# Another order of the exponential units in a transformer layer's attention

## What was changed

The score units and their exponentials of the first three groups are computed in the order 0 1 4 5 2 3 6 7 8 9; the place in the order (n) now chooses the PSUM bank and counts the semaphores, and the unit (u) chooses what is computed and where it is stored. TensorE's wait for the second row copy moves from the third place to the fifth. The first mask, over units 0 to 3, waits for the sixth exponential, not the fourth. The last group keeps its order.

```diff
+        ORDER = (0, 1, 4, 5, 2, 3, 6, 7, 8, 9)
...
-                mask_units(w, 3, probs[:, w % 2, 0:HG, 0:P], [[0, HG]])
+                mask_units(w, 5, probs[:, w % 2, 0:HG, 0:P], [[0, HG]])
                 add_magic(2 + w)
                 split_max(w + 1, 0)
                 mask_units(w, 7, probs[:, w % 2, HG:2 * HG, 0:P], [[0, HG]])
...
-            def exps(w, u):
-                act.wait_ge(st_full, NU * w + u + 1)
-                act.activation(probs[:, w % 2, u, :], ps[:, u % 2, :], ACT.Exp, scale=SCALE).then_inc(exp_done, 1)
+            def exps(w, n):
+                act.wait_ge(st_full, NU * w + n + 1)
+                act.activation(probs[:, w % 2, n if w == LG else ORDER[n], :], ps[:, n % 2, :], ACT.Exp, scale=SCALE).then_inc(exp_done, 1)
...
-            def scores(w, u):
-                if u == 0:
+            def scores(w, n):
+                u = ORDER[n]
+                if n == 0:
                     pe.wait_ge(rows_out, 2 * w + 1)
-                if u == (1 if w == LG else 2):
+                if n == (1 if w == LG else 4):
                     pe.wait_ge(rows_out, 2 * w + 2)
-                wait(pe, exp_done, NU * w + u - 1)
+                wait(pe, exp_done, NU * w + n - 1)
```

More of the change, by code:

```diff
@@ L937, in max_rows @@
                 m.then_inc(rows_full, 1)
-            def scores(w, u):
-                if u == 0:
+            def scores(w, n):
+                u = ORDER[n]
+                if n == 0:
                     pe.wait_ge(rows_out, 2 * w + 1)
-                if u == (1 if w == LG else 2):
+                if n == (1 if w == LG else 4):
                     pe.wait_ge(rows_out, 2 * w + 2)
-                wait(pe, exp_done, NU * w + u - 1)
+                wait(pe, exp_done, NU * w + n - 1)
                 if w == LG:
-                    parts = LAST[u]
+                    parts = LAST[n]
                 elif u < HG:
@@ L952, in scores @@
                     parts = [(2 * (u - 2 * HG) + e, 2, HT * e, HT, HT) for e in range(2)]
-                for h, j, c0, q0, n in parts:
-                    m = pe.matmul(ps[:, u % 2, c0:c0 + n], k_st[0:RP, w, h, P * j:P * j + P], q_st[0:RP, w, h, q0:q0 + n],
+                for h, j, c0, q0, cols in parts:
+                    m = pe.matmul(ps[:, n % 2, c0:c0 + cols], k_st[0:RP, w, h, P * j:P * j + P], q_st[0:RP, w, h, q0:q0 + cols],
                                   start=True, stop=True)
```

## The computation

```python
scores = einsum('bhtd,bhsd->bhts', q, k) * scale
probs = softmax(scores + causal, axis=-1)
x = layernorm(x + (probs @ v) @ Wo + bo)
wq = w.astype(float8_e4m3fn).astype(x.dtype)          # gate, up and down weights
fuse = silu((x @ gate_wq) * gate_scale) * ((x @ up_wq) * up_scale)
x = layernorm(x + (fuse @ down_wq) * down_scale)
```

## Where the time went without the edit

| | |
|---|---|
| time, median of 3 runs | 106.28 us (105.78 to 107.06) |
| profiled execution, its own time | 106.23 us |
| its span, slowest core | 104.5 us (all cores: 100.2 to 104.5) |
| TensorE matmul busy | 86.3 us, 83% |
| VectorE busy | 79.5 us, 76% |
| GpSimd busy | 64.3 us, 62% |
| ScalarE busy | 60.4 us, 58% |

### One profiled run, no edit

The page is one execution under the profiler, slowest core; times in us unless marked ns, Lnnn a source line. Parts: engine busy times, 40 slices in busy tenths (PEclk is TensorE's granted clock), DMA queues, the critical chain, the costliest instruction groups (busy, mean ns, idle before and its releaser), DMA issues. The chain is left out here.

```text
span 104.5 us, 1910 instructions; the slowest of 8 cores (100.2 to 104.5 us)
## 1 busy us (share of the span) xinstructions
PE 86.3 (83%) x686; PEld 56.4 (54%) x686; DVE 79.5 (76%) x143; ACT 60.4 (58%) x109; POOL 64.3 (62%) x97
## 2 busy tenths in 40 slices
PE   5999859979528995899999979999879699999500
PEld 2367334436307652545653655476469499999300
DVE  6577699779999568697789889944548898189780
ACT  0507784581943076787897697979744475455100
POOL 5999019375789069597696969994500854456230
PEclk9999999999995579999999999999999999999996
DMA  0799999582658999000000000000000000000005
GB/s 3 216 199 263 244 133 189 125 323 78 206 154 171 243 207 290 0 13 0 0 0 6 0 0 0 0 6 0 0 0 0 0 0 6 0 0 0 0 0 201
DMA packets 8724, 8.55 MB, mean 82 GB/s; under 512 B 2684, under 2 KB 7692, under 8 KB 8716
## 3 DMA queue, kind: packets, MB, share of 16 engines
q1 hardware_dynamic: 7884, 8.05, 31.3%
q10 hardware_dynamic: 832, 0.40, 1.5%
HBM read 6.43 MB, written 1.57 MB: 77 GB/s over the span
## 5 line engine op out<-in xcount | busy, mean ns | idle before, releaser
L683 DVE TENSOR_REDUCE nmax<-ps 128x2 f32<-128x1024 f32 (+3 forms) x24 | 24.6, 1041 | 6.8 <-PE ps L926 6.7
L499 ACT ACTIVATE probs<-ps 128x512 f32<-128x512 f32 x40 | 22.1, 592 | 6.0 <-PE ps L954 5.7
L954 PE MATMUL ps<-q_st,k_st 98*128 98x256 bf16 (+3 forms) x72 | 14.2, 292 | 2.0 <-ACT q_st L495 1.2
L331 POOL TENSOR_SCALAR_AFFINE_SELECT probs<-probs 128x512 f32<-128x512 f32 x16 | 10.9, 697 | 4.8 <-ACT probs L499 4.8
L407 POOL TENSOR_TENSOR f_l<-f_full,f_h 128x256 fp32r<-128x256 f32 x11 | 8.2, 757 | 6.1 <-ACT f_h L556 6.1
L925 PE MATMUL ps<-k_st,q_st 98*128 98x384 bf16 (+2 forms) x48 | 10.6, 283 | 1.6 <-DVE k_st L647 1.6
L926 PE MATMUL ps<-k_st,q_st 124*128 124x128 bf16 x64 | 10.7, 223 | 0.0
L495 ACT ACTIVATE q_st<-ps 2x1024 bf16<-2x1024 bf16 x8 | 8.1, 1007 | 3.6 <-PE ps L936 3.6
L551 ACT ACTIVATE sgate<-ps,s_gate 128x256 f32<-128x256 f32 x12 | 5.7, 476 | 7.3 <-PE ps L1145 7.3
L413 POOL TENSOR_TENSOR rstd<-veps,half 128x2 f32<-128x2 f32 x4 | 2.9, 722 | 10.3 <-DVE veps L770 6.4
L954 PEld LDWEIGHTS ps<-q_st,k_st 98*128 98x128 bf16 x72 | 5.7, 98 | 6.4 <-ACT probs L499 2.4
(11 more groups left out here) (116 smaller groups left out, 217.7 us busy)
## 6 DMA issues: line engine op xcount, KB each, us to landing
w_raw<-in_ffn_gate_w SPq DMA_DIRECT2D x2, 384.0 KB, 8.1
w_raw<-in_ffn_up_w SPq DMA_DIRECT2D x2, 384.0 KB, 8.1
q_st<-q_scratch SPq DMA_DIRECT2D x4, 192.0 KB, 5.7
k_st<-k_scratch SPq DMA_DIRECT2D x4, 192.0 KB, 6.1
w_raw<-in_ffn_down_w SPq DMA_DIRECT2D x2, 384.0 KB, 8.6
xT<-in_attn_xT SPq DMA_DIRECT2D x2, 256.0 KB, 5.2
resid<-in_attn_x SPq DMA_DIRECT2D x1, 512.0 KB, 9.4
w_qk<-in_attn_Wq ACTq DMA_DIRECT2D x2, 128.0 KB, 4.2
```

What stands on the lines that cost most here:

```text
L331: pool.affine_select(out=blocks, in_=blocks, compare_op=ALU.is_ge, fill=0.0, base=0, pattern=[*pattern, [1, P]], channel_multiplier=-1).th ...
L499: act.activation(probs[:, w % 2, u, :], ps[:, u % 2, :], ACT.Exp, scale=SCALE).then_inc(exp_done, 1)
L683: dve.tensor_reduce(nmax[:, w % 2, i, heads[0]:heads[-1] + 1], src, AX.X, ALU.max, negate=True).then_inc(max_taken, 1)
L954: m = pe.matmul(ps[:, u % 2, c0:c0 + n], k_st[0:RP, w, h, P * j:P * j + P], q_st[0:RP, w, h, q0:q0 + n], start=True, stop=True)
```

## Expected

The prediction took TensorE to bound the kernel where the change acts, at about 9.35 us a middle group. Its terms, 1.1 + 1.75 + 1.75 - 0.1 = 4.5 us of loss, gave 110.8 us, between 109.4 and 112.5.

## On the chip

The kernel now needs 6.3% more time.

| | before | after |
|---|---|---|
| time, median of 10 runs | 106.21 us (104.57 to 107.37) | 112.53 us (110.88 to 112.95) |
| ratio, 95% interval | | 1.063 (1.052 to 1.074): slower; the fastest run after lies 3.5 us above the slowest before |
| profiled execution, its own time | 106.23 us | 112.95 us |
| its span, slowest core | 104.5 us | 111.2 us |
| all its cores | 100.2 to 104.5 us | 106.4 to 111.2 us |

A forecast was written before the change was run, and what follows sets the result against it.

The forecast's parts named there:

- drawing two units forward gains at most 0.1 us a group: Score units behind the second row-maxima copy: TensorE only just got there, so they start no earlier; at most 0.1 us gain.
- the mask's delay passes in full through the rounding and the split to TensorE: Second and third group: GpSimd's first mask starts about 1.75 us later; without slack, TensorE stands still for all of it.
- About 1.1 us in the first group: First group: the mask waits for two more exponential units of 0.56 us each, costing about 1.1 us.
- the predicted 4.5: Whole kernel: the summed loss over the first three groups, 1.1 + 1.75 + 1.75 - 0.1 = 4.5 us.
- a wait costs its own length and nothing more: TensorE's stalls in the first three groups: counted at 1.1, 1.75 and 1.75 us, with no term for a slower clock.
- The way that was named to end not slower: GpSimd's split waits on VectorE's maxima instead, hiding the delay: about 106.0 us; chance within 1% 0.07, faster 0.03.

## Afterwards

### Why the prediction was right about the delay and wrong in its sum

The main cause of the loss is the later wait of GpSimd's first mask: it holds up the split of the row maxima behind it, TensorE waits about 2 us a group for that split, and its clock falls behind these waits. With that wait alone put into the old kernel, the order of the units untouched, the time was 112.30 us, against 112.53 us with the whole change and 106.21 us before. With the new order and the mask moved behind the split of the maxima, the time was 104.19 us, not to be told from the kernel before.

- That drawing two units forward gains at most 0.1 us a group: right. With the mask behind the split, the distance from one group's transposes of the maxima to the next was 9.14 and 9.28 us in the new order and in the old. TensorE, in order, reaches the unit behind the row copy only 0.07 us after the copy ends, even where the unit no longer waits for it, so ScalarE's gap of 0.49 us behind the copy is the time that TensorE takes to get there and deliver, not a wait for the copy.
- That the mask's delay passes in full through the rounding and the split to TensorE, 1.75 us each in the second and third group: right. The idle time before the transposes rose from 0.22 to 1.99 us, and at the full clock the group grew from 9.33 to 11.12 us.
- About 1.1 us in the first group, as two exponentials of 0.56 us: the size came out nearly, in part by luck. From the third exponential to the transposes it was 32.57 to 38.35 = 5.78 us after (core 7) and 35.32 to 39.83 = 4.51 us before (core 1, with the clock at 1.00 in both), so 1.27 us. Before, GpSimd came to the mask 0.39 us after the fourth exponential, and between the fourth and the sixth lies a gap of 0.51 us; the sum had neither, and they nearly cancel. Together the delay is 1.27 + 1.79 + 1.79 = 4.85 us, near the predicted 4.5.
- That a wait costs its own length and nothing more: this step failed. The sum priced a TensorE that stands idle at its idle time only, and put the clock behind it at nothing. With the waits the granted clock fell to 0.50 for stretches of 2.8 us and more, in which TensorE was busy nearly throughout. On six cores that happened twice, 0.90 + 1.01 = 1.9 us beyond the delay on core 7. On core 2 it also happened twice, with a longer first fall, and cost 3.9 us. On core 1, the slowest, it happened after all three waits: between the first transposes and the last mask it took 39.02 us, where 30.77 + 1.79 + 1.79 = 34.35 us is the delay alone, so 4.7 us for the clock. With matmuls of zeros in the waits, and the same delay, the clock stayed at 1.00 and that stretch took 34.35 us.
- That the miss is only 1.7 us is luck in part. The slowest core of the profiled run before, core 0, had paid for a wait of 2.31 us and a fall of its own, from about 31.0 to 37.8 us, ahead of the three transposes in question: it took 10.03 us from the transposes behind that wait to the next, and core 1, which waited 0.42 us and kept 1.00, took 7.64. So the slowest core after was 1.33 us ahead of it at the first group's transposes (40.40 against 41.73 us) and lost 8.2 us in the stretch behind them, and the spans differ by 6.7 us. The median came to 112.53 us, just above the forecast range's end of 112.5. The trace before could have warned: each of the four waits of 2.1 to 2.3 us was followed by a fall.
- The way that was named to end not slower, a split that waits for VectorE's maxima instead: it did not happen. With the mask in front of the split, GpSimd starts the split straight behind the rounding; only with the mask moved behind the split does it idle for the maxima in the second and third group (0.95 and 0.82 us on core 7).

The Trainium skill, "TensorE: Matmul & The Clock Gate", section "What's actually happening", says that the array's clock has two states, that the lower is the default and that activity releases it. The trace agrees: the stretches inside a fall show 0.50, those outside 1.00. The same page, "HAM oscillation — how this bites in real kernels", describes a kernel that waits between bursts of matmuls and pays for the lower clock after its waits, which are given as about 3 to 5 us there. Here shorter waits did it, of 2.0 to 2.5 us, and not after every one: the clock fell on all eight cores behind the first, of 2.28 us and more, on two behind the second and on seven behind the third, both of 2.0 us. Why on those and not on the others was not tried and stays open.

### What to carry to other kernels

Before moving a wait to a later event, read what stands behind it in that engine's list: a 0.6 us mask that nobody needs soon held up a split that TensorE waited for. Where a change makes TensorE wait 2 us in a stretch that was dense, price the wait and the slower clock after it; look in the trace before for a wait of that length and for the granted clock behind it. Where the wait for a copy and the arrival of an in-order engine fall within 0.1 us, drawing other work forward gains nothing.

### What was not expected of the hardware

An idle time of 2.0 to 2.5 us on TensorE, within matmuls that otherwise stood close, could be followed by 2.8 us and more at a granted clock of 0.50. On core 7 the fall came only after work had resumed (1.00 still from 38.4 to 38.8 us, and from 61.5 to 62.7), so TensorE's busy share shows nothing of it; on core 1 the first came at the end of the wait and lasted from about 40.0 to 46.8 us. With the waits filled to 0.3 to 0.6 us of idle time by matmuls on zeros, no fall came in this part of the kernel on any of eight cores, and none in the kernel before behind its waits of 1.0 to 1.6 us at the first group's transposes. On the six cores with two short falls, each cost 0.9 to 1.1 us; the longer first fall of cores 1 and 2 cost 2.3 and 2.5.
